# TensorE's program for eight images written out in full, in place of a loop over seven of them

### What is the reference?

```python
x = _L0_conv_ref(x, ...)                  # group norm, q/k/v, softmax attention, projection, + x
t = _to_tokens(x)
t = t + _L1_attn_ref(_ln_t(t), ...)       # exp features of q and k, context, output projection
t = t + _L1_ffn_ref(_ln_t(t), ...)        # gates, sinkhorn, top_k over all tokens, experts, scatter
x = _from_tokens(t, x)

# the softmax attention, for each image
weight = jnp.einsum('bct,bcs->bts', q * scale, k * scale)
weight = jax.nn.softmax(weight.astype(jnp.float32), axis=-1)
h = jnp.einsum('bts,bcs->bct', weight, v)
```

### Which lines change?

TensorE's program no longer goes through `over_images`, whose loop it shared with the other engines' programs. The same calls are made by a loop of the Python that builds the program, so that the seven backs stand one behind another in TensorE's instructions, each with a constant image number. The other engines keep the loop.

```diff
--- before.py
+++ after.py
@@ -703,7 +703,10 @@
                                        start=kc == 0, stop=kc == KC - 1)
                 mm.then_inc(gate_mm, 1)
 
-            over_images(pe, front, back)
+            front(0)
+            for it in range(B - 1):
+                back(it, True)
+            back(B - 1, False)
 
         @block.scalar
         def _(act):
```

### Where does the old version spend its time?

The page is one execution under the profiler, slowest core; times in us unless marked ns, Lnnn a source line. Parts: engine busy times, 40 slices in busy tenths (PEclk is TensorE's granted clock), DMA queues, the critical chain, the costliest instruction groups (busy, mean ns, idle before and its releaser), DMA issues. The chain is left out here.

```text
span 1789.6 us, 26426 instructions
## 1 busy us (share of the span) xinstructions
PE 1458.8 (82%) x8884; PEld 847.5 (47%) x8884; DVE 1190.6 (67%) x1961; ACT 930.2 (52%) x1234; POOL 60.7 (3%) x61
## 2 busy tenths in 40 slices
PE   4898979897989799998989798979899998611144
PEld 3336643565347543764366535653476346311024
DVE  4687649754885479755976498548855983377612
ACT  3674558464855486465746584648555854200001
POOL 1000000000000000000000000000000000000340
PEclk9899989998999899998999899989999999755557
DMA  5403440046004700362024500460047003210329
GB/s 139 108 1 82 111 119 1 30 107 174 1 24 92 171 25 18 78 133 84 1 66 109 136 1 27 108 176 1 24 90 172 25 0 72 67 44 0 117 45 366
DMA packets 62270, 140.78 MB, mean 79 GB/s; under 512 B 12816, under 2 KB 33040, under 8 KB 62096
## 3 DMA queue, kind: packets, MB, share of 16 engines
q1 hardware_dynamic: 52624, 106.88, 24.1%
q0 software_dynamic: 9472, 31.72, 5.6%
HBM read 35.80 MB, written 27.00 MB: 35 GB/s over the span
## 5 line engine op out<-in xcount | busy, mean ns | idle before, releaser
L781 ACT ACTIVATE probs<-ps 128x1024 f32<-128x1024 f32 x512 | 490.5, 1034 | 158.2 <-PE ps L473 153.4
L1119 DVE TENSOR_TENSOR dacc<-dacc,probs 128x1024 f32<-128x1024 f32 x320 | 369.2, 1218 | 4.9 <-ACT probs L781 4.9
L473 PE MATMUL ps<-q_st,k_st 97*128 97x512 f32 x1024 | 326.3, 444 | 48.8 <-issue 42.3
L473 PEld LDWEIGHTS ps<-q_st,k_st 97*128 97x128 f32 x1024 | 183.3, 199 | 279.2 <-ACT probs L781 178.9
L505 PE MATMUL ps<-probs,v_sb 128*32 128x512 f32 x2048 | 277.3, 614 | 0.0
L1088 DVE RECIPROCAL rec<-ps 128x512 f32<-128x512 f32 x32 | 107.4, 3358 | 64.8 <-PE ps L487 64.8
L1116 DVE TENSOR_TENSOR dacc<-probs 128x1024 f32<-128x1024 f32 x64 | 73.8, 1195 | 74.7 <-ACT probs L781 74.7
L1434 ACT ACTIVATE t_out<-rps 128x512 f32<-128x512 f32 x16 | 8.9, 595 | 220.3 <-PE rps L1422 197.8
L832 ACT ACTIVATE probs<-ps 128x1024 f32<-128x1024 f32 x64 | 65.6, 1025 | 59.1 <-PE ps L602 59.1
L505 PEld LDWEIGHTS ps<-probs,v_sb 128*32 128x32 f32 x2048 | 44.3, 109 | 102.7 <-issue 72.6
L373 PE MATMUL ps<-xn_hi,w_hi 128*128 128x512 f32 x256 | 83.3, 407 | 8.9 <-DVE xn_lo L1031 8.3
(11 more groups left out here) (208 smaller groups left out, 2145.3 us busy)
## 6 DMA issues: line engine op xcount, KB each, us to landing
q_st<-hi SPq DMA_DIRECT2D x256, 128.0 KB, 2.4
k_st<-hi SPq DMA_DIRECT2D x128, 128.0 KB, 2.4
q_st<-lo SPq DMA_DIRECT2D x128, 128.0 KB, 2.4
probs<-in_x POOLq DMA_DIRECT2D x8, 1024.0 KB, 5.3
k_st<-lo SPq DMA_DIRECT2D x64, 128.0 KB, 2.4
t_sb<-in_x POOLq DMA_DIRECT2D x8, 1024.0 KB, 5.6
t_rows<-t_tok SPq DMA_DIRECT2D x8, 1024.0 KB, 6.2
ln_rows<-t_sb SPq DMA_DIRECT2D x8, 1024.0 KB, 7.1
```

The lines of the kernel that those rows point to most:

```text
L473: mm = pe.matmul(ps[:, 2 * (n % BANKS) + i, :], k_st[0:STACK + 1, h, kt * P:kt * P + P], q_st[0:STACK + 1, h, half * HALF:half * HALF + HA ...
L781: act.activation(probs[:, n % RING, :], two_banks(2 * (n % BANKS)), ACT.Exp, scale=QK_SCALE).then_inc(exp_done, 1)
L1119: ins = dve.tensor_tensor(acc, acc, probs[:, n % RING, :], ALU.add)
```

### How fast was the old version?

| | before |
|---|---|
| time, median of 3 | 1799.72 us (1789.66 to 1805.7) |
| the profiled execution: its own time | 1791.65 us |
| its span in the trace | 1789.6 us |
| TensorE matmuls busy | 1458.8 us (82%) |
| VectorE busy | 1190.6 us (67%) |
| ScalarE busy | 930.2 us (52%) |
| mean granted clock of TensorE | 0.891 |

### What did the forecast say?

Inside images the attention scores (TensorE scores, ScalarE exponentials, VectorE sums) were taken as the bound. Gaps of 42.3 us plus 8.4 us quicker restart, together 50.7, less 10 us for VectorE, gave 41 us faster: 1759 us, range 1744 to 1775.

### Did it help?

Change in run time: -2.5%.

The changed kernel takes 1750.18 us (median of 4 runs, 1744.70 to 1752.67), against 1794.72 us before (the three runs of the table above and a fourth). The ratio is 0.9754, with a 95% interval of 0.9714 to 0.9794: 44.5 us faster. The profiled execution took 1749.45 us, with a span of 1747.8 us; its span is 41.8 us shorter than that of before.

What follows compares the result with a forecast made beforehand.

Steps and rivals of the forecast that it cites:

- Gaps of 42.3 us go away with the jumps: Between images, TensorE idles in six gaps where the loop jumps back; removing the jumps was to save their 42.3 us.
- The gap is one jump: At each image start behind a jump back, the whole gap was priced as one loop jump, about 7.2 us.
- A quicker restart behind each of the six gaps gives 8.4 us: At image starts, the eighth exponential call was to come 8.1 us after the first score, not 9.5: six times 1.4 us.
- VectorE's own jump gives 10 us back: VectorE keeps its loop; its 7.2 us jump makes its first sum 3.3 us late, half caught up: 6 x 1.65 us lost.
- The written-out program might starve TensorE: Constant fetching might stall TensorE 7.2 us in each of seven images, about 1810 us; slower by over 1% had chance 0.03.

### Why was the prediction right in its total and wrong in two terms?

The prediction was 1759 us (1744 to 1775), 41 us less than the 1799.72 us that stood for the kernel before; the kernel took 1750.18 us against 1794.72 us, 44.5 us less. Of the 9 us between forecast and time, 5 are that lower median of before. The main cause is that TensorE no longer stands still at the six starts of images behind a jump back: it was idle for 42.3 us there before the change and for 3.1 us after, which is 39.2 us of the 41.8 us between the two profiled spans.

- **Gaps of 42.3 us go away with the jumps: right, but for 3.1 us.** With two of the six jumps back kept, a gap of 7.2 us stood at exactly the two starts behind them, and the kernel took 1760.94 us.
- **The gap is one jump: wrong.** It has two stalls: the jump back (4.0 to 5.0 us of the sequencer's time) and, just behind it, the branch on the flag that skips the row maxima (2.7 to 4.1 us). With the loop kept and only the skipped code left out, the gaps fell to 24.0 us and the kernel to 1762.51 us. What the two share is that they land in code that isn't there yet: in the kernel before, each has a 16 KB instruction fetch within it and ends 1.3 to 1.5 us after that fetch. With TensorE's program written out, so without a jump back, three copies of the skipped code made the forward branch take 4.0 to 7.0 us (0.3 us in most images with one copy) and brought the kernel to 1790.56 us. The Trainium skill, "Runtime: NRT & Kernel Launch", section "Instruction fetch mechanics", says so too: instructions come in blocks of 16 KiB (256 instructions), and a taken branch whose target is outside the two-page window waits for a fetch of the target's page. The trace agrees with the block size (77 fetches, 1.26 MB). By that page's block size and the 128 matmuls with a weight load each in one copy, I estimate one copy at a little over one block, inside that window, and three at over three, outside it; the measured step from 0.3 us to 4.0 to 7.0 us falls between them, and no run here narrows it further. The flag's branch over almost nothing took 0.20 to 0.23 us here, and the loop's branch, where the loop ends, 0.08 us. The Trainium skill, "Advanced Engine Details and Errata", section "Control Flow Timing", gives about 108 ns for compare-and-branch; the measurement decides.
- **A quicker restart behind each of the six gaps gives 8.4 us: missed, in size.** At four of the six starts the eighth exponential did begin about 1.1 us sooner after the first score. But in whole images, in the four whose clock then stayed up the stretches without their gaps are 9.5 us shorter together, and in the other four they are 7.8 us longer, so that about 2 us remain. The forecast took a slow restart as a matter of the gap alone. It isn't, as the granted clock falls without one: with VectorE's program written out as well, two images without any gap had a mean clock of 0.94 and took 185.1 and 185.2 us, another 0.98 and 180.6 us.
- **VectorE's own jump gives 10 us back: wrong.** VectorE's own loop was forecast to take 7.2 us and make its first sum of an image 3.3 us late, half of which would be lost. It took 4.7 to 5.8 us from VectorE's last instruction to its next at images 2 to 6, and the first sum came 1.0 to 2.0 us late. The stage took that up: at the same clock, an image took 180.8 to 181.0 us with VectorE so late and 180.6 us with it in time. So about 0.2 to 0.4 us an image are given back, not 1.65 us. The forecast's two wrong terms, 8.4 us gained and 10 us given back, nearly cancel, which is luck and the reason why the total came out close.
- **The written-out program might starve TensorE: not to any size here.** It happened once, 3.0 us behind the first score of image 1, and as a 2.05 us branch on the flag in image 3, of which TensorE felt 0.16 us. Both were absent with the skipped code left out as well, and that kernel took 1737.91 us, 12.3 us less than the change (by medians of different groups of runs). The gaps make only 3.1 us of that; the rest goes with the clock, which stayed at 0.98 in six of its images against four.

### What carries over to other kernels?

Look for idle time with no releaser where a program jumps, and price a jump by what is fetched at its target, not by its direction: here the flag's branch cost mostly 0.2 to 0.4 us with no fetch in it and 2.7 to 8.1 us with one. Code that is skipped at run time isn't always free, in a loop or out of one. Writing a loop out pays where the engine's jump is exposed: TensorE's gave 44.5 us; VectorE's, hidden by a stage that catches up, gave nothing on top (1758.81 us with both written out).

### What did the runs show of the hardware that was not expected?

- TensorE's sequencer was about 3.5 us ahead of its array in the gate products (jump begun at 424.54 us, last product ended at 427.99 us), which hides that much of a slow branch.
- A slow branch has no one price: 3.5 to 4.2 us and 6.7 to 6.9 us for the same jump back in one run, and up to 8.1 us for the branch over seven copies. The difference lies ahead of the fetch: in that run all six jumps ended 1.3 to 1.5 us after the fetch within them, but the fetch began 1.2 to 1.3 us after the start of the three cheap ones and 4.4 to 4.6 us after that of the three dear ones. What delays it is open.
- The load of one flag from SBUF into a TensorE register took 0.3 to 0.4 us at some starts and 1.0 to 1.1 us at others, in the changed kernel. Why is open.
- The mean granted clock of an image took values from 0.94 to 0.98 within one kernel with the same instructions (VectorE's program written out too), worth 3 to 5 us of about 181 us. Which start brings which was not found.
